# Two convolution stages of a GRU kernel: the layout of x and the number format of the later products

**Profile.** How to read it: one execution, slowest core, us unless ns; L and a number is a source line. 1 busy time by engine, 2 the same in 40 slices (tenths; PEclk the granted TensorE clock), 3 DMA queues, 4 the chain that set the end, 5 groups by cost and what they waited for, 6 DMA issues and landing times.

```text
span 1237.5 us, 15341 instructions
## 1 busy us (share of the span) xinstructions
PE 1182.9 (96%) x5518; PEld 986.4 (80%) x5518; DVE 539.3 (44%) x811; ACT 500.2 (40%) x934; POOL 17.2 (1%) x19
## 2 busy tenths in 40 slices
PE   1997999899989999999999999999999999999997
PEld 1976788787878888888888888888888888888886
DVE  2835766476655333333333333333333333333333
ACT  4436766576755333323333323333332333332332
POOL 0400000000000000000000000000000000000000
PEclk9999999899989999999999999999999999999999
DMA  9978888788853111111011111001111101111100
GB/s 244 293 176 161 167 173 175 170 183 174 173 149 77 54 32 35 34 34 32 24 29 34 34 34 34 25 25 34 34 34 34 28 24 34 34 34 34 32 17 21
DMA packets 288354, 97.98 MB, mean 79 GB/s; under 512 B 212752, under 2 KB 282384, under 8 KB 286272
## 3 DMA queue, kind: packets, MB, share of 16 engines
q1 hardware_dynamic: 283968, 96.29, 33.1%
q10 hardware_dynamic: 4352, 1.25, 0.4%
HBM read 63.34 MB, written 34.14 MB: 79 GB/s over the span
## 4 chain that ended last, share of the span: by engine, by line
PE 89%; ACT 3%; issue 2%; SPq 2%; DMA 2%; DVE 2%; ACTq 0%; DVEq 0%
PE bank L779 80%; PE bank L801 4%; PE bank L741 2%; PE bank L768 2%; SPq L347 1%; ACT tmp L561 1%; ACT x_parts L551 1%; SPq L358 1%; DMA early<-early_result 1%; ACT bank L519 0%; ACT toep_early L500 0%; DMA xres<-stage 0%; DVE stage L679 0%; DVE x_parts L668 0%; DMA tap_pad<-tap_rows 0%
## 5 line engine op out<-in xcount | busy, mean ns | idle before, releaser
L779 PE MATMUL bank<-w_ih_hi,xT_hi 128*128 128x512 f32 x768 | 308.2, 401 | 0.0
L779 PE MATMUL bank<-w_ih_hi,xT_lo 128*128 128x512 f32 x768 | 302.2, 394 | 0.0
L779 PE MATMUL bank<-w_ih_lo,xT_hi 128*128 128x512 f32 x768 | 302.2, 393 | 0.0
L779 PE MATMUL bank<-w_hh_hi,hT_hi 128*128 128x512 f32 x768 | 299.6, 390 | 0.0
L779 PE MATMUL bank<-w_hh_lo,hT_hi 128*128 128x512 f32 x768 | 299.5, 390 | 0.0
L779 PE MATMUL bank<-w_hh_hi,hT_lo 128*128 128x512 f32 x768 | 298.8, 389 | 0.0
L779 PEld LDWEIGHTS bank<-w_ih_hi,xT_lo 128*128 128x128 f32 x768 | 145.6, 190 | 31.8
L779 PEld LDWEIGHTS bank<-w_hh_hi,hT_lo 128*128 128x128 f32 x768 | 144.2, 188 | 30.4
L779 PEld LDWEIGHTS bank<-w_ih_hi,xT_hi 128*128 128x128 f32 x768 | 146.1, 190 | 27.2 <-ACT bank L519 0.4
L779 PEld LDWEIGHTS bank<-w_ih_lo,xT_hi 128*128 128x128 f32 x768 | 146.1, 190 | 26.8
L779 PEld LDWEIGHTS bank<-w_hh_hi,hT_hi 128*128 128x128 f32 x768 | 144.4, 188 | 28.1
(11 more groups left out here) (59 smaller groups left out, 802.3 us busy)
## 6 DMA issues: line engine op xcount, KB each, us to landing
x_unit<-in_x_dram SPq DMA_DIRECT2D x64, 256.0 KB, 4.7
toep_ring<-kernel_parts SPq DMA_DIRECT2D x128, 128.0 KB, 3.3
out_dram<-outZ SPq DMA_DIRECT2D x256, 64.0 KB, 1.6
xres<-stage SPq DMA_DIRECT2D x32, 384.0 KB, 5.0
xT<-xres SPq DMA_DIRECT2D x192, 64.0 KB, 1.9
early<-early_result SPq DMA_DIRECT2D x4, 1024.0 KB, 13.8
xT<-early SPq DMA_DIRECT2D x60, 64.0 KB, 2.0
w_ih_raw<-in_L_cond_W_ih_dram SPq DMA_DIRECT2D x12, 256.0 KB, 7.8
```

Of the source, the lines that this page charges most:

```text
L779: mm = nc.tensor.matmul(psum[:, :], a[:, rows], b[w][:, cols], start=False, stop=stop and n == 2, skip_group_check=True)
```

**Starting point.**

| what | value |
|---|---|
| time, median of 3 runs | 1239.94 us (1235.38 to 1240.62) |
| span of the profiled execution | 1237.5 us |
| granted TensorE clock, mean | 0.991 |
| PE busy | 1182.9 us (96%) |
| PE weight loads busy | 986.4 us (80%) |
| VectorE busy | 539.3 us (44%) |
| ScalarE busy | 500.2 us (40%) |
| GpSimd busy | 17.2 us (1%) |
| late products (L801), first and last start | 86.4 and 394.6 us |

**Reference program.**

```python
# x: (128, 64, 512); cond_2048: (128, 512), the taps and also the GRU's initial state
def reference(x, cond_2048, L0_cond_b, L1_cond_W_ih, L1_cond_W_hh, L1_cond_b_ih, L1_cond_b_hh):
    ...
    def _L0_cond_ref(x, w, b):
        K = w.shape[0]
        D = x.shape[-1]
        y = jax.lax.conv_general_dilated(x, w, window_strides=(1,), padding=[(K - 1, 0)], feature_group_count=D, dimension_numbers=('NWC', 'WIO', 'NWC'))
        return y + b
    ...
        def cell(h, x):
            gi = x @ W_ih + b_ih
            gh = h @ W_hh + b_hh
            i_r, i_z, i_n = jnp.split(gi, 3, axis=-1)
            h_r, h_z, h_n = jnp.split(gh, 3, axis=-1)
            r = jax.nn.sigmoid(i_r + h_r)
            z = jax.nn.sigmoid(i_z + h_z)
            n = jnp.tanh(i_n + r * h_n)
            h_new = (1.0 - z) * n + z * h
            return (h_new, h_new)
    ...
    x = x + _L0_cond_ref(x, cond_2048[:, None, :], L0_cond_b)
    x = x + _L1_cond_ref(cond_2048, x, L1_cond_W_ih, L1_cond_W_hh, L1_cond_b_ih, L1_cond_b_hh)
    return x
```

**Patch.** For the early stage, x is loaded as before into a second buffer and then copied on chip into a layout with the batch index innermost, two quarters by GpSimd and two by VectorE, so that each product reads 128 neighbouring elements instead of elements 64 apart. Of the eight early Toeplitz blocks VectorE now writes six and ScalarE two. The wait for the first GRU input moves from the first early product to the ninth, and VectorE evicts two early banks between its low parts of the weights instead of one.

For the late stage, the taps are no longer split in two parts: each pair is one fp32 product of 128 columns. x isn't split either; GpSimd copies it, four pairs at a time, into a ring of seven buffers with the batch innermost. A bank now holds four pairs (64 banks instead of 128, five points a step instead of ten), a load of taps covers eight pairs with the same number of bytes, and VectorE alone adds the bias and moves a bank out.

```diff
--- before.py
+++ after.py
@@ -13,7 +13,7 @@
 BANK = 512
 RING = 4
 EARLY = 16
-POINTS = 10
+POINTS = 5
 BULK_FIRST, BULK_LAST = 1, 13
 
 
@@ -51,12 +51,14 @@
     G0 = D // C0
     NB0 = G0 * P // BANK
     QUARTERS = 4
+    ACT_BLOCKS = 2
 
     PAIRS = D // 2
-    NBANK = PAIRS // 2
-    BLOCK = 4
+    GROUP = 4
+    NBANK = PAIRS // GROUP
+    BLOCK = 2 * GROUP
     NBLOCK = PAIRS // BLOCK
-    HL_RING, T_RING = 3, 4
+    XC_RING, T_RING = 7, 4
     UNIT = 32
     NUNIT = PAIRS // UNIT
     STAGE = 16
...
@@ -99,11 +101,10 @@
     x_at = top[0]
     x_unit = [place(f"x_unit{n}", B * UNIT) for n in range(2)]
     toep_at = top[0]
-    TOEP = 2 * BLOCK * P
-    toep_ring = place("toep_ring", T_RING * TOEP, F32R)
+    TOEP = BLOCK * P
+    toep_ring = place("toep_ring", T_RING * TOEP)
     toep = [toep_ring[:, n * TOEP:(n + 1) * TOEP] for n in range(T_RING)]
-    parts = [place(f"x_parts{n}", BLOCK * 2 * B, F32R) for n in range(HL_RING)]
-    tmp = [place(f"tmp{n}", 2 * B) for n in range(2)]
+    x_by_channel = [place(f"x_by_channel{n}", GROUP * B) for n in range(XC_RING)]
     stage = [place(f"stage{n}", STAGE * B) for n in range(2)]
     outT = place("outT", D)
     r, z, n_gate, q = (place(n, D) for n in ("r", "z", "n_gate", "q"))
@@ -123,18 +124,21 @@
 
 
     top[0] = x_at
-    x_early = place("x_early", B * G0)
+    x_early = place("x_early", G0 * B)
     assert top[0] <= toep_at
     top[0] = toep_at
     toep_early = place("toep_early", G0 * P)
+    quarter_at = top[0]
     quarter = [None] * QUARTERS
     for n in reversed(range(QUARTERS)):
         quarter[n] = place(f"early_result{n}", G0 // QUARTERS * B)
     assert top[0] <= gru_end
+    top[0] = quarter_at
+    x_by_batch = [place(f"x_by_batch{n}", B // QUARTERS * G0) for n in range(QUARTERS)]
+    assert top[0] <= gru_end
 
     top[0] = w_at["hh"]
     k_full = place("k_full", KB * P)
-    k_parts = place("k_parts", KB * 2 * P, F32R)
     x_row_by_k = place("x_row_by_k", D)
     tap_rows = place("tap_rows", D, parts=EARLY)
     tap_zeros = place("tap_zeros", D, parts=EARLY)
...
@@ -282,13 +277,18 @@
 
             return toep_early[:, :].rearrange("p (g q u h) -> p q h u g", g=G0, q=QUADS, u=EARLY)[:, c // 2, c % 2]
 
-        def x_block(j):
-            c0 = j % (UNIT // BLOCK) * BLOCK
-            unit = j // (UNIT // BLOCK) % 2
-            return x_unit[unit][:, :].rearrange("p (b g) -> p g b", g=UNIT)[:, c0:c0 + BLOCK, :]
-
-        def part_block(j, low):
-            return parts[j % HL_RING][:, :].rearrange("p (g l b) -> p g l b", l=2, b=B)[:, :, low, :]
+        def x_early_quarter(b4):
+
+            bs = slice(b4 * B // QUARTERS, (b4 + 1) * B // QUARTERS)
+            return x_early[:, :].rearrange("p (g b) -> p b g", b=B)[:, bs]
+
+        def x_by_batch_quarter(b4):
+            return x_by_batch[b4][:, :].rearrange("p (b g) -> p b g", g=G0)
+
+        def x_group(m):
+            c0 = m % (UNIT // GROUP) * GROUP
+            unit = m // (UNIT // GROUP) % 2
+            return x_unit[unit][:, :].rearrange("p (b g) -> p b g", g=UNIT)[:, :, c0:c0 + GROUP]
 
         block = ctx.enter_context(nc.Block())
 
@@ -297,12 +297,12 @@
             sp.dma_start(tap_rows[:, :], taps[K - EARLY:K, :]).then_inc(tap_rows_loaded, 16)
             sp.dma_start(h0[:, :], taps).then_inc(h0_loaded, 16)
             sp.dma_start(x_row[:, :], x[:, 0, :]).then_inc(x_row_loaded, 16)
-            for b4 in range(4):
-                bs = slice(b4 * B // 4, (b4 + 1) * B // 4)
+            for b4 in range(QUARTERS):
+                bs = slice(b4 * B // QUARTERS, (b4 + 1) * B // QUARTERS)
                 sp.dma_start(
-                    x_early[:, :].rearrange("p (b g) -> p b g", g=G0)[:, bs],
+                    x_by_batch[b4][:, :].rearrange("p (b g) -> p b g", g=G0),
                     x[bs, 0:EARLY, :].rearrange("b s (c g) -> (s c) b g", g=G0),
-                ).then_inc(x_early_loaded, 16)
+                ).then_inc(x_early_loaded[b4], 16)
 
             def load_weights(w, matrix):
                 for g in GATES[w]:
...
@@ -353,17 +353,17 @@
                 unit, g = j * BLOCK // UNIT, j * BLOCK % UNIT
                 for c in range(2):
                     ch = unit * 2 * UNIT + c * UNIT + g
-                    first = kernel_parts[ch:ch + BLOCK, :, 0:T]
-                    source = bass.AP(first.tensor, first.offset, [[1, T], [P, 2 * BLOCK], [1, T]])
+                    first = kernel_rows[ch:ch + BLOCK, 0:T]
+                    source = bass.AP(first.tensor, first.offset, [[1, T], [P, BLOCK], [1, T]])
                     sp.dma_start(
-                        toep[j % T_RING][c * T:(c + 1) * T].bitcast(F32).rearrange(
+                        toep[j % T_RING][c * T:(c + 1) * T].rearrange(
                             "s (n e) -> s n e", e=P)[:, :, c * T:(c + 1) * T],
                         source,
                     ).then_inc(toep_loaded[j % T_RING], 16)
 
             def store_stage(n):
                 unit, g = n * STAGE // UNIT, n * STAGE % UNIT
-                sp.wait_ge(stage_ready, (n + 1) * STAGE // 2)
+                sp.wait_ge(stage_ready, (n + 1) * STAGE // GROUP)
                 for c in range(2):
                     e = place_of(unit * 2 * UNIT + c * UNIT + g)
                     sp.dma_start(xres[0:LATE, e:e + STAGE, :].rearrange("u g b -> u (g b)"),
...
@@ -391,12 +391,12 @@
                 if m % 2 == 0 and m >= 2 and m // 2 + 3 < NBLOCK:
                     sp.wait_ge(conv_done, m)
                     load_toep(m // 2 + 3)
-                if m % 8 == 2 and m > 2:
-                    store_stage(m // 8 - 1)
-                unit, b4 = (m + 21) // 16, (m + 21) % 16 // 2
-                if m % 2 and 2 <= unit < NUNIT and b4 < 4:
+                if m % 4 == 1 and m > 1:
+                    store_stage(m // 4 - 1)
+                unit, b4 = m // 8 + 2, m % 8 - 3
+                if unit < NUNIT and 0 <= b4 < 4:
                     if b4 == 0:
-                        sp.wait_ge(x_lo_ready, (unit - 1) * UNIT // BLOCK)
+                        sp.wait_ge(x_by_channel_ready, (unit - 1) * UNIT // GROUP)
                     load_x_quarter(unit, b4)
 
             def store_out(u, t):
...
@@ -445,8 +445,12 @@
                 block_rows[:, :].rearrange("c (q u h) -> c q u h", q=QUADS, u=EARLY),
                 ident[0:C0, 0:C0].rearrange("c (q h) -> c q h", q=QUADS).unsqueeze(2).to_broadcast(
                     [C0, QUADS, EARLY, 2])).then_inc(block_rows_set, 1)
-            nc.gpsimd.memset(k_parts[:, :].bitcast(F32).rearrange("p (k j) -> p k j", j=P)[:, :, T:P],
+            nc.gpsimd.memset(k_full[:, :].rearrange("p (k j) -> p k j", j=P)[:, :, T:P],
                              0.0).then_inc(k_zeroed, 1)
+
+            for b4 in (1, 3):
+                pool.wait_ge(x_early_loaded[b4], 16)
+                nc.gpsimd.tensor_copy(x_early_quarter(b4), x_by_batch_quarter(b4)).then_inc(x_early_pool_ready, 1)
 
             pool.wait_ge(bias_loaded, 16 * 4)
             nc.gpsimd.tensor_tensor(bias_rz[:, :], bias_rz[:, :], bias_tmp[:, :], ALU.add).then_inc(bias_rz_ready, 1)
@@ -455,7 +459,15 @@
                     pool.wait_ge(w_hi_ready, n + 1)
                     low_weights(nc.gpsimd, w, k, g).then_inc(w_lo_pool_ready, 1)
             pool.wait_ge(early_done, NB0)
-            nc.gpsimd.memset(toep_ring[:, :].bitcast(F32), 0.0).then_inc(toep_cleared, 1)
+            nc.gpsimd.memset(toep_ring[:, :], 0.0).then_inc(toep_cleared, 1)
+            for m in range(NBANK):
+                unit = m // (UNIT // GROUP)
+                if m % (UNIT // GROUP) == 0:
+                    pool.wait_ge(x_unit_loaded[unit % 2], 16 * 8 * (unit // 2 + 1))
+                if m >= XC_RING:
+                    pool.wait_ge(conv_done, m - XC_RING + 1)
+                nc.gpsimd.tensor_copy(x_by_channel[m % XC_RING][:, :].rearrange("p (g b) -> p b g", b=B),
+                                      x_group(m)).then_inc(x_by_channel_ready, 1)
 
         @block.scalar
         def _(act):
...
             act.wait_ge(conv_bias_loaded, 16 * (QUADS + 2))
             act.wait_ge(x_row_done, 1)
+            act.wait_ge(k_full_ready, 1)
             for k in range(KB):
                 nc.scalar.activation(xT[0][:, k * P:(k + 1) * P], ps_x0[:, k * P:(k + 1) * P], ACT.Identity,
                                      bias=bias_d[:, k:k + 1],
                                      scale=k_full[:, k * P + T - 1:k * P + T]).then_inc(y0_ready, 1)
             act.wait_ge(y0_ready, KB)
...
                 nc.scalar.activation(psum[:, :], bias, ACT.Copy).then_inc(done, 1)
@@ -536,41 +545,17 @@
             put_bias(ps_hn, bias_hn[:, :], bias_hn_put)
 
             act.wait_ge(y0_ready, KB)
-            act.wait_ge(k_parts_stored, 16 * QUADS)
-            act.wait_ge(toep_early_ready, C0 // 2)
-            act.wait_ge(toep_early_dve_ready, C0 // 2)
+            act.wait_ge(kernel_rows_stored, 16 * QUADS)
```

(162 more changed lines are left out.)

8 lines of the change are left out of this document (removed).

**After the run.** The kernel now needs 2.5% less time.

| | before | after |
|---|---|---|
| time, median | 1240.28 us (1235.38 to 1241.12) | 1207.23 us (1205.46 to 1208.65) |
| ratio to before, 95% interval | | 0.9748 (0.9731 to 0.9765) |
| span of the profiled execution | 1237.5 us | 1205.2 us |
| GRU step 1: start of its first product with W_hh on PE | 83.2 us | 83.1 us |
| GRU step 14: end of the state transposes ahead of it on PE | 395.3 us | 362.9 us |

The kernel is 33 us faster; the median of the kernel before now includes a fourth run. The last three rows, read from the timelines of the two profiles, place all of the 32.3 us between the spans: 0.1 us before step 1, nothing behind step 13, and 312.1 - 279.8 = 32.3 us between these two marks, in steps 1 to 13, where the late convolution is woven in.

A forecast was written before the change was run, and what follows sets the result against it. The prediction took PE to bound the kernel and summed 6 us (early stage), 4 us (late products) and 20 us (late gaps and clock) to 30 us less, so 1210 us, range 1195 to 1230.

The forecast's parts named there:

- PE bounds the kernel, and only the early and the late stage can change: Whole kernel: a plain GRU step takes PE 16.8 us without a gap, so early and late stage time counts.
- The early stage, 28.4 us of products down to 14 and 6 us of it counted: Early products on PE: x side by side cuts them from 28.4 to about 14 us, 6 us of it credited.
- The credit of 6 us: Early stage: only 6 us counted, since step 0 needs W_hh's low parts, which VectorE finishes only at 63.8 us.
- The late products, 4 us less: Late stage: 256 fp32 pairs at 0.22 us take PE 57 us instead of 61, 4 us less.
- About 20 of the 32 us of gaps and lowered clock recovered: Late stage: half the tap bytes and a 32-pair ring recover about 20 of 32 us of late-tap gaps and lowered clock.
- ScalarE's and VectorE's relief: Late stage: the single VectorE eviction replaces more work than it adds; no term of its own in the sum.
- GpSimd's copies of 1.5 to 3 us would fit: Late stage: GpSimd's 64 copies of perhaps 1.5 to 3 us each fit into 300 us.
- The way it could have ended slower: Late stage: contiguous fp32 record still 0.222 us, 52 us more on PE, about 1272 us; chance of slower 0.07.

**Why the prediction was right in its time, and where a step of it was not.**

**The main cause of the measured outcome.** The kernel went from 1240.3 to 1207.2 us because SyncE, which issues nearly all transfers one after the other, has half as many tap loads to issue during the late convolution (64 instead of 128 in all, each with a median of about 0.64 us of issue; in steps 1 to 13 they sum to 57 instead of 105 us). Before, its issues covered 280 of the 312 us of GRU steps 1 to 13, and transfers that PE needed were issued late: 22.0 us of PE gaps, 19.1 us of them ended by the landing of a tap load, and a granted clock of 0.97 over the stage. After, they cover 226 of 280 us, the gaps are 2.9 us and the clock is 0.99. Gaps are 19 us of the gain, the clock behind them about 7 to 8 us, shorter products 5.6 us. The runs show that issue time is enough to bring more than half of it back: with 84 loads of 1 KB more on SyncE and the DMA share unchanged at 0.72, the new kernel took 1225.2 us, whereas with 52 loads of 128 KB more on ScalarE's queue and the DMA share at 0.85 it took 1213.8 us. How much of the gain is owed to the longer lead of the tap loads, which are issued 24 pairs ahead of their use instead of 12, was not separated.

**PE bounds the kernel, and only the early and the late stage can change.** Right. Behind step 13 both kernels take 842 us.

**The early stage, 28.4 us of products down to 14 and 6 us of it counted.** The speed of the products was right for most of them: 0.112 us a record, against 0.222 us with x at a stride of 64 elements, from the same data in the same product. The first 24 records, behind 9 us of idle time, were 0.21 us apart even so, for a reason that stays open, and with some 1.3 us of waits for evictions the early products took 18.6 us and not 14. The Trainium skill, page "SBUF — State Buffer", section "Door 1: The DMA port swizzle", says that SBUF has "16-byte cachelines" and that an access which crosses to a new line pays a penalty. By that rule the old reads, 256 bytes apart, pay at each element; the trace agrees, with twice the time a record.

The credit of 6 us is the step that failed: it was worth 0. With the early part alone put back as it had been, the new kernel took 1206.8 us, and GRU step 1 begins at 83.2 us before and 83.1 us after. PE did come to the products with W_hh of step 0 nine microseconds earlier (57.25 instead of 66.37 us) and waited for none of their low parts, and then sat idle:

```profile
50.45 15.02 DMA early<-early_result
66.86 1.89 DMA xT<-early
...
68.76 0.63 ACT L558 ACTIVATE xT_hi<-xT 128x512 fp32r<-128x512 f32 x1 [10.83 <-DMA xT<-early]
...
72.08 0.77 PE L735 MATMUL bank<-w_ih_hi,xT_hi 128*128 128x512 f32 x1 [6.51 <-ACT bank L528]
...
72.00:77.00 5.00, 4.92 (x12) 3.93 (x13) 2.87 (x5) 2.75 (x5) 0.00 (x0) 0.51 0.98 156
```

These are rows of the kernel after: its chain of waits, its timeline and a window. The same store in the chain of the kernel before:

```profile
59.11 7.42 DMA early<-early_result
```

The last early store is issued at 50.45 us, 8.7 us sooner than the 59.11 us of before, but takes 15.02 us to land where it had taken 7.42; it was issued behind the weights and the other stores, and that these held it up is the likely reason. So x of step 1 is loaded 1.1 us earlier and not nine. ScalarE waits for it with the high part of x, and behind that in ScalarE's order stands the bias that PE's next bank needs (L528, the releaser in PE's row). So PE waits 6.5 us, and then runs 5 us at a granted clock of 0.51, the 1.2 GHz level: the 12 products from 72.08 us take 4.8 us instead of 12 x 0.227 = 2.7 us, which takes the other 2 us. The prediction had looked at one input of step 0, the low parts of W_hh, and not at the transfer that feeds step 1. A copy of 1 MB more ahead of the weights, in the kernel after, moved the loads of x by 1.9 us and the start of step 1 by 1.4 us, which fits a limit by the transfers; how much of it is the DMA engines and how much the order of issue was not separated.

**The late products, 4 us less.** Right, slightly too small: a pair takes 0.22 us as said, and an undisturbed step 21.32 instead of 21.76 us, 5.6 us over 12.8 steps.

**About 20 of the 32 us of gaps and lowered clock recovered.** Right as a mechanism at the point where PE stands, as it was late taps, and too small: about 27 us came back. That surplus and the missing 6 us of the early stage cancel, so it is luck that 1210 us lay so near. What stood behind the late taps was put wrongly. Half the tap bytes and a ring of 32 pairs were named as what makes the taps come in time; the number of transfers that SyncE issues was missing. With half the bytes but the old number of loads, and the old lead, 17.8 us of gaps were back and the kernel took 1224.1 us. With the loads doubled on the same queue at the new lead of 24 pairs it took 1234.7 us, and the gaps moved from the taps to the stage buffers. In the kernel before, issuing the outputs after the taps brought 5 us only. The bytes by themselves do not explain it (7 us for nearly as many on ScalarE's queue), the long lead did not prevent it, and the order brought little; more transfers on SyncE's queue do bring it back, even at 1 KB each (1225.2 us). What the lead is worth at the new number of loads stays open. Bytes and issues aren't fully apart either: SyncE's rows grew from 226 to 248 us when the other queue's bytes were added, so the issues themselves got longer. The Trainium skill, page "DMA: Bandwidth & Descriptors", section "Rules for kernel authors", says that spreading transfers over the issuing engines doesn't help bandwidth and "only saves sequencer issue time". Here that issue time was worth about 20 us: 56 additional loads of 128 KB cost 27 us on SyncE's queue, and 52 cost 7 us on ScalarE's.

**ScalarE's and VectorE's relief.** About right that it adds little: of the 22.0 us of gaps before, 3.7 us are named after VectorE's eviction or its split of x, 0.9 us of these ended with a tap load, and all are gone. Whether less work there helped in another way wasn't tried by itself.

**GpSimd's copies of 1.5 to 3 us would fit.** They fit, and took 1.1 us each, 70 of 280 us, and PE never waited for one.

**The way it could have ended slower**, an fp32 record at 0.222 us even when x is side by side, didn't occur: 0.10 us a record in the late stage (0.81 us for eight), 0.112 in the early one behind its first 24 records.

Not tried: the kernel before with fewer, larger tap loads, and the kernel after at the old lead with the new number of loads. The first would show what the number of issues is worth without any new product format, the second what the lead is worth.

**What to carry to other kernels.**

When PE's idle time is put down to "issue", open the timeline of the queue that issues the transfers and add up its rows. In this kernel's variants a queue covered for 89 to 94% of the stage went with 16 to 27 us of PE gaps, one covered for 87% with 9 us and one for 81% with 3 us. Shifting the order, a long ring or half the bytes of a transfer did not take the gaps away at such a coverage. Count transfers, as a load of 64 KB and one of 128 KB kept the queue about equally long (0.62 and 0.64 us), and move some to a queue that is idle. A stage that gets faster ahead of a transfer is worth only as much as that transfer moves (here 1.1 us of nine): follow what the next stage waits for before crediting it.

**What the runs showed of the hardware that was not expected.**

- The issue time on SyncE hardly follows the size (medians): 0.42 us for 1 KB, 0.62 us for 64 KB of taps, 0.64 us for 128 KB; the 256 KB loads of x in pieces of 128 bytes took 1.5 us.
- While GpSimd copies x, two of VectorE's operations with both inputs in SBUF got longer in the late stage, `q<-h,n_gate` from 681 to 919 ns and `xT_lo<-xT,xT_hi` from 693 to 876 ns, while `h<-n_gate,q`, also with two inputs in SBUF, stayed at 693 ns: all 11 `q<-h,n_gate` from 100 to 340 us ran beside a copy, and no `h<-n_gate,q` did. The evictions `stage<-bank,bias_pair`, with one input in PSUM, stayed at 693 ns beside the copies. PE did not wait for the longer ones. The Trainium skill, page "SBUF — State Buffer", section "Who interferes with whom", says that a VectorE instruction with two inputs in SBUF contends with a GpSimd instruction that reads SBUF; the trace agrees, with 0.2 us more for each.
- A product of 512 columns behind a group of fp32 products takes 0.31 us to the next one instead of 0.23 us, so each switch costs about 0.08 us, an estimated 5 us over 64 banks.
